# Graph attention in two halves of 64 node rows on two column tiles, its sums laid out by node by a product

## The chip, the cores and the metric

The kernel runs on one core of a Trainium2 chip. A core has five engines with queues of their own: TensorE (PE; its weight loads are listed as PEld), VectorE (DVE), ScalarE (ACT), GpSimd (POOL) and SyncE (SP), which issues most of the plain transfers. The engines meet by semaphores alone. On-chip memory is SBUF (128 partitions) and PSUM (8 banks per partition, 512 fp32 values in each), where TensorE's products land. The metric is the device time of one execution in microseconds (us), the median of several runs.

## The reference

The program computes two layers of a graph network on 12,500 nodes with 256 features, and 212,500 edges sorted by their destination `dst` (each node has a loop to itself, so none is without edges). Layer 0 is a tensor-product convolution, done in a stage of its own that ends near 2299 us and that the change leaves alone, but for two small loads ahead of it. Layer 1 is what matters here:

```
xp    = (x @ lin_w).reshape(N, 8, 32)              # 8 heads of 32 features
a_i, a_j = einsum(xp, att_i), einsum(xp, att_j)    # N x 8 each
alpha = leaky_relu(a_i[dst] + a_j[src], 0.2)       # a score for each edge and head
amax  = segment_max(alpha, dst)                    # over the edges of a node
ex    = exp(alpha - amax[dst])
alpha = ex / (segment_sum(ex, dst)[dst] + 1e-16)
out   = segment_sum(xp[src] * alpha[:, :, None], dst)   # N x 256
out   = elu(layernorm(out) * ln_w + ln_b) + x
x     = layernorm(x + out)
```

## The kernel before

Attention is the phase `ord` (`attend_in_order`). It takes the sorted edges in 119 groups of 1792, and each group as 14 tiles of 128: edge 14p + k of a group lies on partition p in tile k, so a partition holds 14 edges in a row. The nodes of a group's edges lie in a window of 128 rows that begins at the group's first node. A check on the data at run time (`spans`, `fit`) picks this phase; another branch covers data that don't fit it. The work goes in turns of four groups, so that buffers are chosen by a constant.

For one group:

- SP loads the ids (`meta`), then `a_i` of the window's 128 nodes (`ai`), whose row address it first reads from `start_i` into a register; both count 16 on `meta_in`, and GpSimd waits for 32.
- GpSimd issues 14 indirect DMAs (line 2310), one a tile, each of which fetches 128 rows of `xp | a_j` into `xg`. It waits for `agg_done` of the group that used the buffer four groups ago.
- VectorE makes `sel` (line 2560): 128 x 14 x 128 entries, 1 where an edge belongs to a row of the window. TensorE transposes its 14 tiles (`turn_over`, line 2326), four at a time, ScalarE copies them (`sel_t`), and `spread` (line 2337) multiplies each with `ai`, so that every edge has its node's `a_i` in PSUM (`mine`).
- The maximum over a node's edges is a segmented scan. Leaky ReLU is monotone, so the maximum is taken over `a_j` alone. ScalarE copies `a_j` of all tiles into `own` (`take_own`, line 2435). VectorE scans forward and back along a partition's 14 edges in all 8 heads in one instruction (line 2585, `ahead` and `back`; `marks`, on PSUM, holds a large negative number where the node changes, and adds it so that the maximum starts anew). The last value of each partition must go on into the next one: `turn_ends` on TensorE transposes the ends of the 128 partitions, and the marks of those that hold a change anywhere (`broken`), to 8 rows of 128 (lines 2349, 2350), `chain` on VectorE copies the marks back to SBUF (`broken_t`, line 2604) and scans over them (2606, 2608), `spread_chains` transposes back, and `maxima` scans the lines again from the values that came in.
- `logits` (from line 2628) and `exponent` make the scores; `weigh` (line 2741) multiplies the rows by them in four parts of 4, 4, 3 and 3 tiles; `add_up` (line 2378) sums by node: weights `sel`, 128 x 128, moving tile `xg`, 128 x 264, 14 products into one PSUM bank `ord_a` of two.
- A node whose edges lie in two groups is carried over: `hand_on` (lines 2367, 2369) takes the last node's row of the group before out of `agg_s`, `fall` scales it, and one more product adds it to row 0 (line 2421).
- ScalarE copies the sums to `agg_s` (line 2458). Division (`denominators`, `invert`, `divide`), both layer norms and ELU work in place on the PSUM bank.

The order on each engine is written by hand in `turn(i)`: while a group is weighed and summed, the next group's maxima are found and the last one's rows are finished, in between. On VectorE these lie between the four parts of `weigh`, on TensorE between the products of `add_up`.

## Time and profile before

| | |
|---|---|
| median of 3 runs | 4448.03 us (4446.38 to 4452.43) |
| profiled execution | 4454.25 us, span 4452.3 us |
| mean granted TensorE clock | 0.905 of 2.4 GHz |
| TensorE products busy | 3996.4 us (90%) |
| weight loads busy | 2534.7 us (57%), beside the products |
| VectorE busy | 3650.5 us (82%) |
| GpSimd busy | 3246.0 us (73%) |
| ScalarE busy | 1557.2 us (35%) |

The span runs from the first instruction to the last of one profiled execution; its time adds what lies around it. Attention takes its second half, from 2299 us on. The shares are means over both stages. "Busy" on GpSimd counts the issue of an indirect DMA, not the time that its rows need. In the rows further down, `ord_` stands before the names of attention and `sub_` before those of the first stage; an arrow `<-` ahead of an engine or a name says what ended a wait. "issue" is time in which an engine waited for nothing that the profile shows.

### The profile page before, as it was taken

The numbers are of one execution on the slowest core, as the hardware profiler recorded it, in microseconds if no ns is written. First come the engines' busy times: TensorE is split into PE (matmuls) and PEld (weight loads), VectorE is DVE, ScalarE is ACT, GpSimd is POOL, SyncE is SP. The second block draws the span as 40 slices with busy tenths as digits, with TensorE's granted clock in tenths as the row PEclk, the third lists the DMA queues.
The fourth block names the chain that finished last, engine by engine and source line by source line (L and its number), as shares of the span: only waits on it lengthen the run. The fifth ranks groups of instructions, "written<-read, shape, count | busy, mean of one in ns | idle before, by whom it ended". The sixth has DMA issues, their size and how long they took to land. (4 is left out here: it accounts for less than half of the span.)

```text
span 4452.3 us, 108195 instructions
## 1 busy us (share of the span) xinstructions
PE 3996.4 (90%) x29552; PEld 2534.7 (57%) x29552; DVE 3650.5 (82%) x10502; ACT 1557.2 (35%) x3203; POOL 3246.0 (73%) x3381
## 2 busy tenths in 40 slices
PE   6899999999999999999858999999989999889998
PEld 5444444444444444444446767767666676666665
...
GB/s 276 190 200 209 195 210 200 202 205 196 208 199 207 199 198 209 195 208 199 198 129 121 125 123 124 125 123 124 125 123 124 125 123 123 125 124 123 124 124 81
DMA packets 444308, 728.14 MB, mean 164 GB/s; under 512 B 147720, under 2 KB 280154, under 8 KB 444236
## 3 DMA queue, kind: packets, MB, share of 16 engines
...
q14 instruction: 43, 0.35, 0.0%
...
## 5 line engine op out<-in xcount | busy, mean ns | idle before, releaser
L982 POOL DMA_INDIRECT sub_xg<-y_rows,sub_meta x1668 | 1629.7, 977 | 575.0 <-issue 448.6
L2310 POOL DMA_INDIRECT ord_xg<-xpa_rows,ord_meta x1666 | 1595.6, 958 | 510.8 <-issue 462.7
L2378 PE MATMUL ord_a<-ord_xg,ord_sel 128*128 128x264 f32 x3332 | 1146.0, 479 | 118.0 <-DVE ord_xg L2741 117.2
L1032 PE MATMUL sub_a<-sub_mids,sub_sel 128*32 128x128 f32 (+1 forms) x13344 | 908.9, 309 | 177.5 <-DVE sub_mids L1318 174.6
L2378 PEld LDWEIGHTS ord_a<-ord_xg,ord_sel 128*128 128x128 f32 x3332 | 724.6, 239 | 258.1 <-DVE ord_xg L2741 129.4
L1318 DVE TENSOR_TENSOR sub_mids<-sub_w,sub_xg 128x384 f32<-128x384 f32 x1668 | 843.7, 547 | 0.0
L1032 PEld LDWEIGHTS sub_a<-sub_mids,sub_sel 128*32 128x32 f32 x13344 | 409.2, 110 | 600.6 <-DVE sub_mids L1318 308.4
L1313 DVE TENSOR_TENSOR sub_mids<-sub_w,sub_xg 128x256 f32<-128x256 f32 x834 | 351.1, 421 | 319.3 <-DMA sub_xg<-y_rows,sub_meta 246.5
L1012 PE MATMUL sub_w<-sub_fc,sub_ht 64*128 64x256 f32 x3336 | 595.2, 434 | 0.0
L2741 DVE TENSOR_TENSOR ord_xg<-ord_xg,ord_prob 128x1024 f32<-128x1024 f32 x476 | 510.2, 1072 | 0.0
L1298 DVE SCALAR_TENSOR_TENSOR sub_sel<-sub_dve,sub_rel,sub_meta 128x128 f32<-128x128 f32 x1668 | 499.5, 342 | 0.0
L1012 PEld LDWEIGHTS sub_w<-sub_fc,sub_ht 64*128 64x128 f32 x3336 | 254.6, 187 | 350.5 <-issue 323.3
L2337 PEld LDWEIGHTS ord_i<-ord_ai,ord_sel_t 128*128 128x128 f32 x3332 | 442.3, 213 | 7.7
L2444 ACT ACTIVATE ord_sel_t<-ord_s 128x512 f32<-128x512 f32 x476 | 257.4, 541 | 510.4 <-PE ord_s L2326 510.4
L2337 PE MATMUL ord_i<-ord_ai,ord_sel_t 128*128 128x8 f32 x3332 | 431.2, 269 | 0.0
L1186 ACT ACTIVATE sub_agg_s<-sub_a 128x256 f32<-128x256 f32 x556 | 213.0, 383 | 605.0 <-PE sub_a L1032 561.0
L2326 PE MATMUL ord_s<-ident,ord_sel 128*128 128x128 f32 x1666 | 282.6, 288 | 57.5 <-ACT ord_sel_t L2444 56.9
L2326 PEld LDWEIGHTS ord_s<-ident,ord_sel 128*128 128x128 f32 x1666 | 192.7, 146 | 196.8 <-issue 183.3
L1174 ACT ACTIVATE sub_ht<-sub_h 128x384 f32<-128x384 f32 x278 | 136.3, 490 | 468.5 <-PE sub_h L999 463.7
L999 PE MATMUL sub_h<-sub_es,sub_fc 128*128 128x384 f32 x556 | 268.7, 567 | 25.4 <-DMA sub_fc<-in_fc_w_dram 15.3
L2560 DVE TENSOR_TENSOR ord_sel<-ord_rel,ord_dve 128x1792 f32<-128x1792 f32 x119 | 240.6, 2022 | 14.6
L2585 DVE TENSOR_TENSOR_SCAN ord_ahead<-ord_dve,ord_own 128x128 f32<-128x128 f32 x238 | 100.5, 422 | 73.2 <-ACT ord_own L2435 50.5
...
## 6 DMA issues: line engine op xcount, KB each, us to landing
...
ord_xg<-xpa_rows,ord_meta POOLq DMA_INDIRECT x1666
ord_x_rows<-x_rows SPq DMA_DIRECT2D x119, 128.0 KB
out_dram<-ord_res SPq DMA_DIRECT2D x119, 128.0 KB
```

Source lines behind the costliest of these rows:

```text
L982: nc.gpsimd.indirect_dma_start(xg[:, b, k], None, y, bass.IndirectOffsetOnAxis(ids[:, b, 0, k:k + 1], 0))\
L999: nc.tensor.matmul(psum_h[:, 0:HALF_PAIRS * P], fc1[:], es[:, b, part], start=True, stop=True).then_inc(h_done, 1)
L1012: mm = nc.tensor.matmul(psum_w[:, 2 * (u % 2) + h, 0:4 * MUL], ht[part, b, u], fc2[part], start=True, stop=True, skip_group_check=True)
L1032: mm = nc.tensor.matmul(a[ROWS * m:ROWS * (m + 1), 0:w].rearrange("p (q f) -> p q f", f=MUL), sel[:, b, k, m], of, start=(j == 0), stop=(j ...
L1298: a = nc.vector.scalar_tensor_tensor(out=sel[:, b, k], in0=ramp.unsqueeze(1).to_broadcast(shape), scalar=rel[:, b, k:k + 1], in1=ea[:, b, ...
L1313: nc.vector.tensor_tensor(mids[:, d:d + 2, 0::7], w[:, :, 0:2], xg[:, b, 2 * u:2 * u + 2, 0:MUL].unsqueeze(2).to_broadcast([P, 2, 2, MUL]) ...
L1318: a = nc.vector.tensor_tensor(mids[:, d + h, 1:7].rearrange("p (q c) f -> p q c f", q=2), w[:, h, 2:4].unsqueeze(2).to_broadcast(shape), x ...
L2310: nc.gpsimd.indirect_dma_start(xg[:, b, k], None, xpa, bass.IndirectOffsetOnAxis(ids[:, b, k:k + 1], 0))\
L2326: last_mm = nc.tensor.transpose(psum_s[:, k % 4], sel[:, b, k], c["ident"][:])
L2337: last_mm = nc.tensor.matmul(psum_i[:, k * HEADS:(k + 1) * HEADS], sel_t[:, k], ai[:, b], start=True, stop=True, skip_group_check=True)
L2378: mm = nc.tensor.matmul(psum_a[b % 2][:, 0:WIDE], sel[:, b, k], xg[:, b, k], start=(k == 0), stop=(k == TILES - 1 and not has(i, b, -1)), ...
L2741: nc.vector.tensor_tensor(x, x, prob[:, k0:k1].unsqueeze(3).to_broadcast([P, k1 - k0, HEADS, HEAD_DIM]), ALU.mult).then_inc(msg_done, k1 - k0)
```

## The change

Each group of 1792 edges becomes two halves of 896. Half n has the tiles k with k % 2 = n, and edge 7p + j of a half lies on partition p in tile 2j + n. Each half has a window of 64 rows that begins at its own first node.

- `sel` is 128 x 14 x 64, and a transpose takes the tiles of both halves at once: 7 instead of 14, in two turns instead of four. `ai` has the first half's 64 nodes on partitions 0 to 63 in its first 8 columns and the second half's on 64 to 127 in the other 8, with zeros elsewhere, so 7 products of 16 columns replace 14 of 8. SP loads it in two pieces.
- `add_up` has weights of 128 x 64 and sends the halves to two column tiles of TensorE, partitions 0 to 63 and 64 to 127 of a new PSUM bank `ord_c` (two of them). ScalarE copies this to `agg_s`, and a new product `pack_rows` with a table `pack` (`place_rows`, on VectorE) lays the rows out by node in `ord_a`, of which there is now one; it also adds up a node whose edges lie in both halves. Division and all behind it work on that.
- A scan's line is now two of 7 edges with 2 more entries each (144 columns, not 128), and the chain over partitions has 256 links, not 128. Its marks come from a host-made list `att_ends`, the destination at both ends of each link, which SP loads, ScalarE scales (`scale_ends`) and VectorE subtracts (`find_breaks`); the copy of `broken_t`, `any_change` and the transposes of `broken` go.
- On VectorE the divisions and their statistics move from around the second part of `weigh` to behind `chain` and `fall`. The parts are 4, 4, 4 and 2 tiles. `hand_row` lies in the bank of `mine`.
- The preparation before both layers also loads the halves' first and last nodes, checks that each half fits 64 rows, and makes tables of the halves' starts.

The core of the diff:

```diff
 # preparation, SP
+sp.dma_start(half_first[:], io["half_first"].rearrange("(o n) -> o n", o=1)).then_inc(loaded, 16)
+sp.dma_start(half_last[:], io["half_last"].rearrange("(o n) -> o n", o=1)).then_inc(loaded, 16)
...
 # attention, SP: load_meta
+    elif is_pair(g, 0):
+        sp.wait_ge(zeroed, 2)
     sp.dma_start(meta[:, b], ...).then_inc(meta_in[b], 16)
-    at = start_of(g)
-    sp.dma_start(ai[:, b], att[bass.ds(at, WINDOW), HEADS:2 * HEADS]).then_inc(meta_in[b], 16)
+    sp.dma_start(ends[:, b]..., io["att_ends"][bass.ds(g, 1)]...).then_inc(meta_in[b], 16)
+    for n in range(2):
+        at = sp.value_load(c["half_i"][0:1, bass.ds(2 * g + n, 1)], min_val=0, max_val=NODES_PAD)
+        sp.dma_start(ai[HALF_ROWS * n:HALF_ROWS * (n + 1), b, HEADS * n:HEADS * (n + 1)],
+                     att[bass.ds(at, HALF_ROWS), HEADS:2 * HEADS]).then_inc(meta_in[b], 16)
...
 # GpSimd
-wait_alone(pool, meta_in[b], 32 * (i + 1))
+wait_alone(pool, meta_in[b], 64 * (i + 1))
...
 # TensorE: spread, turn_ends, add_up, pack_rows
-for k in range(half * HALF, (half + 1) * HALF):
-    nc.tensor.matmul(psum_i[:, k * HEADS:(k + 1) * HEADS], sel_t[:, k], ai[:, b], ...)
+for j in range(HALF):
+    nc.tensor.matmul(psum_i[:, j * 2 * HEADS:(j + 1) * 2 * HEADS], sel_t[:, j], ai[:, b], ...)
...
-for d, of in enumerate((ahead[:, :, TILES], back[:, :, 1])):
-    nc.tensor.transpose(psum_m[0:HEADS, 2 * d], of, c["ident"][:])
-    last_mm = nc.tensor.transpose(psum_m[0:HEADS, 2 * d + 1], broken[:, d], c["ident"][:])
+for d, of in enumerate((ahead[:, :, :, HALF], back[:, :, :, 1])):
+    for n in range(2):
+        last_mm = nc.tensor.transpose(psum_m[0:HEADS, 2 * d + n], of[:, :, n], c["ident"][:])
...
-mm = nc.tensor.matmul(psum_a[b % 2][:, 0:WIDE], sel[:, b, k], xg[:, b, k], ...)
+j, n = k // 2, k % 2
+mm = nc.tensor.matmul(psum_c[b % 2][HALF_ROWS * n:HALF_ROWS * (n + 1), 0:WIDE], sel[:, b, j, n], xg[:, b, k], ...)
...
+def pack_rows(g, b, first):
+    wait_alone(pe, placed, g + 1)
+    wait_alone(pe, copied, g + 1)
+    if not first:
+        wait_alone(pe, pre_done, g)
+    nc.tensor.matmul(psum_a[:, 0:WIDE], pack[:, b % 2], agg_s[:, b % 2], ...).then_inc(packed, 1)
...
 # TensorE's order within a group, at product k
 if k == 2 and has(i, b, -1):
     hand_on(g, b, not has(i, b, -2))
+    pack_rows(g - 1, (b - 1) % TURN, not has(i, b, -2))
 if k == 2 and more:
     turn_ends(g + 1, False)
-if k in (0, 3, 4, 6) and more:
-    turn_over(g + 1, after, (0, 3, 4, 6).index(k), False)
+if k in (0, 4) and more:
+    turn_over(g + 1, after, k // 4, False)
...
 # ScalarE
+def scale_ends(g, b, i, first):
+    act.wait_ge(meta_in[b], 64 * (i + 1))
+    if not first:
+        act.wait_ge(broke, g)
+    nc.scalar.activation(ends_f[:], ends[:, b], ACT.Copy, scale=NEG).then_inc(ends_scaled, 1)
...
 # VectorE
+nc.vector.memset(ai[:], 0.0).then_inc(zeroed, 1)
 nc.vector.memset(zeros[:], 0.0).then_inc(zeroed, 1)
...
+def place_rows(g, b, first):
+    if not first:
+        dve.wait_ge(packed, g - 1)
+    nc.vector.tensor_scalar(pack[:, b % 2], c["ramp"][:], place[:, bass.ds(g, 1)], None, ALU.is_equal)\
+        .then_inc(placed, 1)
+
+def find_breaks(g):
+    dve.wait_ge(ends_scaled, g + 1)
+    nc.vector.tensor_tensor(broken[:], ends_f[:, :, 1:], ends_f[:, :, 0:CHAIN], ALU.subtract).then_inc(broke, 1)
...
 # VectorE: chain
 dve.wait_ge(ends_turned, g + 1)
-nc.vector.tensor_copy(broken_t[:], psum_m[0:HEADS, 1::2]).then_inc(started, 1)
-dve.wait_ge(started, 2 * g + 2)
+dve.wait_ge(broke, g + 1)
+dve.wait_ge(started, g + 1)
...
 # VectorE: divisions
-dve.wait_ge(copied, g + 1)
-nc.vector.tensor_scalar(inv[:, 0], psum_a[b % 2][:, FEAT:WIDE], SOFTMAX_EPS, None, ALU.add)
+dve.wait_ge(packed, g + 1)
+nc.vector.tensor_scalar(inv[:, 0], psum_a[:, FEAT:WIDE], SOFTMAX_EPS, None, ALU.add)
```

Three places show the order. The first is SyncE's queue where attention begins: the loads for the first group, `ord_meta` and `ord_ai`. Before:

```order
L2247 DMA ord_meta<-in_att_meta_dram 128x56
L2241 TENSOR_LOAD start_i
L2241 ISA x2
L2250 ISA
L2250 DMA ord_ai<-att_rows 128x8
```

And of the changed kernel, for the same group:

```order
L2278 DMA ord_meta<-in_att_meta_dram 128x56
L2280 DMA ord_ends<-in_att_ends_dram 8x514
L2283 TENSOR_LOAD half_i
L2283 ISA x2
L2284 ISA
L2284 DMA ord_ai<-att_rows 64x8
L2283 TENSOR_LOAD half_i
L2283 ISA x2
L2284 ISA
L2284 DMA ord_ai<-att_rows 64x8
```

One more transfer stands in between, and a second register load with its transfer behind; GpSimd's first call waits for all four.

The second is VectorE inside a group, from the first part of the weighting (L2741 before, L2830 now) to the second part's followers; `ord_xg` are the rows being weighted, `ord_a` the sums of the group before, `ord_drop` belongs to the carried row. Before:

```order
L2741 TENSOR_TENSOR ord_xg<-ord_xg,ord_prob 128x4x256
L2651 TENSOR_SCALAR ord_inv<-ord_a 128x8
L2585 SCALAR_TENSOR_TENSOR ord_ahead<-ord_dve,ord_own 128x128
L2585 SCALAR_TENSOR_TENSOR ord_back<-ord_dve,ord_own 128x128
L2657 RECIPROCAL ord_inv<-ord_inv 128x8
L2663 TENSOR_TENSOR ord_a<-ord_a,ord_inv 128x256
L2741 TENSOR_TENSOR ord_xg<-ord_xg,ord_prob 128x4x256
L2670 BN_STATS ord_stats<-ord_a 128x6
L2601 COPY ord_chain_f<-ord_chain_f 8x1
L2604 COPY ord_broken_t<-ord_m 8x256
L2605 ISA
L2606 SCALAR_TENSOR_TENSOR ord_chain_f<-ord_broken_t,ord_chain_f,ord_m 8x128
```

Now:

```order
L2830 TENSOR_TENSOR ord_xg<-ord_xg,ord_prob 128x4x256
L2671 SCALAR_TENSOR_TENSOR ord_ahead<-ord_dve,ord_own 128x144
L2671 SCALAR_TENSOR_TENSOR ord_back<-ord_dve,ord_own 128x144
L2665 TENSOR_TENSOR ord_broken<-ord_ends_f 8x512
L2830 TENSOR_TENSOR ord_xg<-ord_xg,ord_prob 128x4x256
L2687 COPY ord_chain_f<-ord_chain_f 8x1
L2692 SCALAR_TENSOR_TENSOR ord_chain_f<-ord_broken,ord_chain_f,ord_m 8x256
L2695 SCALAR_TENSOR_TENSOR ord_chain_b<-ord_broken,ord_m 8x256
L2809 TENSOR_TENSOR ord_drop<-ord_i,ord_tops 1x8
L2812 TENSOR_SCALAR ord_drop<-ord_drop 1x8
L2740 TENSOR_SCALAR ord_inv<-ord_a 128x8
L2746 RECIPROCAL ord_inv<-ord_inv 128x8
```

The scans stand directly behind the first part now, with the subtraction of the ends behind them, and the four instructions on `ord_inv` and `ord_a` stand behind the chain and the carried row.

The third is TensorE at the start of a group, from its first two messages (L2378, now L2418) on; `ord_m` receives the transposed ends. Before:

```order
L2378 MATMUL ord_a<-ord_xg,ord_sel 128x264 x2
L2367 MATMUL ord_hand_row<-ord_agg_s,ord_hand_col 1x264
L2369 MATMUL ord_hand_row<-ord_tops,ident 1x8
L2349 MATMUL ord_m<-ident,ord_ahead 8x128
L2350 MATMUL ord_m<-ident,ord_broken 8x128
L2349 MATMUL ord_m<-ident,ord_back 8x128
L2350 MATMUL ord_m<-ident,ord_broken 8x128
L2378 MATMUL ord_a<-ord_xg,ord_sel 128x264
```

Now:

```order
L2418 MATMUL ord_c<-ord_xg,ord_sel 64x264 x2
L2406 MATMUL ord_i<-ord_agg_s,ord_hand_col 1x264
L2408 MATMUL ord_i<-ord_tops,ident 1x8
L2431 MATMUL ord_a<-ord_agg_s,ord_pack 128x264
L2386 MATMUL ord_m<-ident,ord_ahead 8x128 x2
L2386 MATMUL ord_m<-ident,ord_back 8x128 x2
L2418 MATMUL ord_c<-ord_xg,ord_sel 64x264 x2
```

The product that lays out the rows stands ahead of the transposes that `chain` on VectorE waits for; there are four of these as before, none of them of `broken`.

## Rows read from the trace of the kernel before

**Rows 1.** The page, part 4: chain that ended last, share of the span by engine.

```profile
PE 23%; DVE 10%; issue 6%; POOL 5%; ACT 2%; DMA 1%; DVEq 0%; POOLq 0%; SPq 0%; ACTq 0%
```

**Rows 2.** Groups of instructions on GpSimd, 2200 to 4452 us: xcount | busy us, mean ns | idle us before, releasers.

```profile
L2310 POOL DMA_INDIRECT ord_xg<-xpa_rows,ord_meta x1666 | 1595.6, 958 | 510.8 <-issue 462.7 <-PE ord_a L2378 44.5 <-DMA ord_ai<-att_rows 3.6
```

**Rows 3.** Timeline of GpSimd, first and last row fetch of attention: start us, us, what.

```profile
2303.36 0.97 POOL L2310 DMA_INDIRECT ord_xg<-xpa_rows,ord_meta  x1 [3.56 <-DMA ord_ai<-att_rows]
...
4405.24 0.96 POOL L2310 DMA_INDIRECT ord_xg<-xpa_rows,ord_meta  x1 [0.30 <-issue]
```

**Rows 4.** Line 2435 (`take_own`), 2460 to 2560 us, then waits of 3000 to 3500 us.

```profile
L2435 ACT ACTIVATE ord_own<-ord_xg x6: 392/396/399, 2470.6 to 2556.7; 128x112 f32<-128x112 f32 x6
...
L2435 ACT ACTIVATE ord_own<-ord_xg x28: 394/402/409, 3013.5 to 3489.0; 128x112 f32<-128x112 f32 x28
  DMA ord_xg<-xpa_rows,ord_meta: 32.2, 21
```

**Rows 5.** Groups of instructions on VectorE, 3000 to 3500 us.

```profile
L2560 DVE TENSOR_TENSOR ord_sel<-ord_rel,ord_dve 128x1792 f32<-128x1792 f32 x29 | 58.6, 2022 | 3.7
...
L2585 DVE TENSOR_TENSOR_SCAN ord_ahead<-ord_dve,ord_own 128x128 f32<-128x128 f32 x57 | 24.1, 423 | 17.1 <-ACT ord_own L2435 15.3
...
L2728 DVE TENSOR_TENSOR ord_carry<-ord_hand_row,ord_shrink 1x256 f32<-1x256 f32 x29 | 12.0, 412 | 23.2 <-ACT ord_shrink L2503 23.2
...
L2604 DVE COPY ord_broken_t<-ord_m 8x256 f32<-8x256 f32 x28 | 11.3, 402 | 0.0
...
L2628 DVE TENSOR_TENSOR ord_raw<-ord_i,ord_xg 128x112 f32<-128x112 f32 x28 | 7.5, 267 | 0.0
...
L2651 DVE TENSOR_SCALAR ord_inv<-ord_a 128x8 f32<-128x8 f32 x28 | 4.5, 162 | 4.7 <-ACT ord_agg_s L2458 4.5
```

**Rows 6.** Timeline of TensorE, start of one group at the high clock.

```profile
3048.11 1.16 PE L2378 MATMUL ord_a<-ord_xg,ord_sel 128*128 128x264 f32 x4
3049.19 0.61 PE L2367 MATMUL ord_hand_row<-ord_agg_s,ord_hand_col 128*1 128x264 f32 x2
...
3050.20 0.61 PE L2378 MATMUL ord_a<-ord_xg,ord_sel 128*128 128x264 f32 x2
```

**Rows 7.** Timeline of TensorE, the same stretch of group 117 at the low clock.

```profile
4409.43 1.04 PE L2367 MATMUL ord_hand_row<-ord_agg_s,ord_hand_col 128*1 128x264 f32 x2
...
4411.04 0.42 PE L2350 MATMUL ord_m<-ident,ord_broken 128*8 128x128 f32 x1
```

**Rows 8.** Timeline of TensorE in the first stage: messages on four column tiles.

```profile
1502.93 1.07 PE L1032 MATMUL sub_a<-sub_mids,sub_sel 128*32 128x128 f32 x16 [1.20 <-DVE sub_mids L1318]
```

**Rows 9.** Busy time by stretch: stretch, us, then each engine, granted clock, DMA.

```profile
3000.00:3500.00 500.00, 461.41 (x2347) 349.41 (x2347) 434.40 (x1279) 217.82 (x430) 379.21 (x397) 0.85 0.46 124
```

**Rows 10.** Timeline of VectorE and GpSimd in the first stage.

```profile
1498.87 1.48 DVE L1329 TENSOR_TENSOR sub_node_rows<-sub_node_rows,sub_loop_odds 128x1280 f32<-128x1280 f32 x1
...
1499.05 2.13 POOL L982 DMA_INDIRECT sub_xg<-y_rows,sub_meta  x1 [0.30 <-issue]
```

**Rows 11.** Timeline of GpSimd and ScalarE: last call of a group, `take_own` behind it.

```profile
3044.74 0.95 POOL L2310 DMA_INDIRECT ord_xg<-xpa_rows,ord_meta  x1 [0.30 <-issue]
...
3047.74 0.40 ACT L2435 ACTIVATE ord_own<-ord_xg 128x112 f32<-128x112 f32 x1
```

**Rows 12.** Timeline at the start of attention: SP's queue and VectorE.

```profile
2299.64 0.34 SPq L2247 DMA_DIRECT2D ord_meta<-in_att_meta_dram  x1
...
2301.02 0.35 SPq L2250 DMA_DIRECT2D ord_ai<-att_rows  x1
...
2301.13 0.28 DVE L2530 MEMSET ord_zeros<- 128x264 f32 x1
```

**Rows 13.** Timeline behind the last rows: sums of 117, divisions of 117 and 118.

```profile
4426.40 0.39 ACT L2458 ACTIVATE ord_agg_s<-ord_a 128x264 f32<-128x264 f32 x1 [4.35 <-PE ord_a L2421]
4426.82 0.17 DVE L2651 TENSOR_SCALAR ord_inv<-ord_a 128x8 f32<-128x8 f32 x1 [2.58 <-ACT ord_agg_s L2458]
...
4436.18 0.13 DVE L2651 TENSOR_SCALAR ord_inv<-ord_a 128x8 f32<-128x8 f32 x1
```

More of the change, by code:

```diff
@@ L67 @@
 ATT_GROUPS = math.ceil(EDGES / GROUP)
+HALF_EDGES = HALF * P
+HALF_ROWS = WINDOW // 2
+HALVES = 2 * GROUPS
 HIDDEN_AT, COPY_AT, ADD_AT = 7, 1, 4
@@ L2148, in attend_in_order @@
         near = meta[:, :, 2 * TILES:].rearrange("p b (d k) -> p b d k", d=2)
-        ai = ph.sb("ai", [WINDOW, TURN, HEADS])
+        ai = ph.sb("ai", [WINDOW, TURN, 2 * HEADS])
+        ends = ph.sb("ends", [HEADS, TURN, 2, CHAIN + 1], I32)
+        ends_f = ph.sb("ends_f", [HEADS, 2, CHAIN + 1])
         xg = ph.sb("xg", [P, TURN, TILES, WIDE])
@@ L2153, in attend_in_order @@
         rel = ph.sb("rel", [P, TILES])
-        sel = ph.sb("sel", [P, TURN, TILES, WINDOW])
-        sel_t = ph.sb("sel_t", [WINDOW, TILES, P])
+        sel = ph.sb("sel", [P, TURN, HALF, 2, HALF_ROWS])
+        sel_t = ph.sb("sel_t", [WINDOW, HALF, P])
         row_no = ph.sb("row_no", [P, 1])
+        place = ph.sb("place", [P, GROUPS])
+        pack = ph.sb("pack", [P, 2, WINDOW])
         step_f = ph.sb("step_f", [P, GROUPS])
@@ L2161, in attend_in_order @@
         change = ph.sb("change", [P, 2, TILES])
-        any_change = ph.sb("any_change", [P, 2])
-        broken = ph.sb("broken", [P, 2, HEADS])
-        own = ph.sb("own", [P, HEADS, LINE])
-        ahead = ph.sb("ahead", [P, HEADS, LINE])
-        back = ph.sb("back", [P, HEADS, LINE])
-        best = ph.sb("best", [P, HEADS, LINE])
-        chain_f = ph.sb("chain_f", [HEADS, 2, P + 1])
-        chain_b = ph.sb("chain_b", [HEADS, P + 1])
-        broken_t = ph.sb("broken_t", [HEADS, 2, P])
+        broken = ph.sb("broken", [HEADS, 2, CHAIN])
+        own = ph.sb("own", [P, HEADS, 2, LINE])
+        ahead = ph.sb("ahead", [P, HEADS, 2, LINE])
+        back = ph.sb("back", [P, HEADS, 2, LINE])
+        best = ph.sb("best", [P, HEADS, 2, LINE])
+        chain_f = ph.sb("chain_f", [HEADS, 2, CHAIN + 1])
+        chain_b = ph.sb("chain_b", [HEADS, CHAIN + 1])
         raw = ph.sb("raw", [P, TILES, 2, HEADS])
@@ L2385, in turn @@
                         pe.wait_ge(ln_in, 32)
-                        nc.tensor.matmul(psum_a[1][:], c["one_row"][:], ln_row[:], start=True, stop=True)\
+                        nc.tensor.matmul(psum_a[:], c["one_row"][:], ln_row[:], start=True, stop=True)\
                             .then_inc(ln_spread, 1)
-                        for q in range(QUARTS):
+                        for q in range(2):
                             turn_over(0, 0, q, True)
                         turn_ends(0, True)
-                        spread(0, 0, 0, 0, True)
                         spread_chains(0, 0)
-                        spread(0, 0, 0, 1, True)
+                        spread(0, 0, 0, True)
                     for b in range(TURN):
@@ L2425, in turn @@
                             pe.nop().then_inc(summed, 1)
+                    if type(i) is int and i > 0:
+                        pack_rows(ATT_GROUPS - 1, (ATT_GROUPS - 1) % TURN, False)
                 in_turns(pe, ATT_GROUPS, TURN, turn)
@@ L2485, in turn @@
                         take_own(0, 0, 0, True)
-                        for q in range(QUARTS):
+                        scale_ends(0, 0, 0, True)
+                        for q in range(2):
                             turn_out(0, q, True)
@@ L2495, in turn @@
                         if has(i, b, -1):
-                            copy_out(g - 1, (b - 1) % TURN)
+                            copy_out(g - 1, (b - 1) % TURN, i if b > 0 else i - 1)
                         if more:
                             take_own(g + 1, after, after_i, False)
-                            for q in range(QUARTS):
+                            scale_ends(g + 1, after, after_i, False)
+                            for q in range(2):
                                 turn_out(g + 1, q, False)
@@ L2706, in elu @@
                     dve.wait_ge(power_done, g + 1)
-                    nc.vector.scalar_tensor_tensor(out=rows_of(b), in0=rows_of(b), scalar=-1.0, in1=power[:],
+                    nc.vector.scalar_tensor_tensor(out=rows, in0=rows, scalar=-1.0, in1=power[:],
                                                    op0=ALU.max, op1=ALU.add).then_inc(elu_done, 1)
@@ L2750, in turn @@
                         norm_weights()
+                        place_rows(0, 0, True)
                         find_ends(0)
+                        find_breaks(0)
                         chain(0, 0, True)
@@ L2778, in turn @@
                             fall(g, b)
+                            denominators(g - 1, before)
+                            invert(g - 1)
+                            divide(g - 1, before)
+                            spreads(g - 1, before, 0)
+                        if past:
                             moments(g - 1, 0)
@@ L2793, in turn @@
                             select(g + 2, (b + 2) % TURN, i + (b + 2) // TURN, not has(i, b, 2 - TURN))
+                        if more:
+                            place_rows(g + 1, after, not past)
                         if more:
@@ L3072, in laid_out, with by_halves @@
     grouped = (GROUPS, P, TILES)
+    def by_halves(v):
+        return v.reshape(GROUPS, 2, P, HALF).transpose(0, 2, 3, 1).reshape(GROUPS, P, TILES)
+    chain = (GROUPS, 2 * P, HALF)
+    chain_ends = np.stack([
+        np.concatenate([dst_before.reshape(chain)[:, 0:1, 0], dst.reshape(chain)[:, :, HALF - 1]], axis=1),
+        np.concatenate([dst.reshape(chain)[:, :, 0], dst_after.reshape(chain)[:, -1:, HALF - 1]], axis=1)], axis=1)
     def split(v, fill):
```

252 lines of the change are left out of this document (149 added, 103 removed).

## The prediction

> **What bounds the kernel now.** The page's chain gives TensorE 23% and GpSimd 5% [rows 1], which reads as a TensorE bound; I checked it against the engine that fetches the rows. Attention issues 1666 indirect DMAs on GpSimd, 14 for each of 119 groups. The row that groups them has 958 ns each and 510.8 us of idle time, of which 462.7 is put down to no one [rows 2]: it is there ahead of every call. First and last call start 2101.88 us apart [rows 3], over 1665 steps 1.262 us each, so 14 are 17.67 us and 119 groups 2103 us. 0.958 and a gap of 0.30 already make 1.26; nothing is left for waits. The 44.5 us put down to TensorE [rows 2] are gaps of the usual 0.30 in which a semaphore happened to move. So a group takes 17.67 us whatever TensorE does.
>
> The other engines follow closely. At 2470 to 2557 us they are behind the rows, and `take_own` starts five groups in 86.1 us, 17.2 each: that is their own pace. At 3000 to 3500 us ScalarE waits in 21 of 28 groups for rows to land [rows 4]. What the change can gain in the middle of the stage is therefore nothing; what it can lose begins when the others need more than 17.67, or when a GpSimd call takes longer.
>
> **The change part by part: VectorE's round.** From the 17.2 I take the wait for `shrink`, 23.2 us over 29 = 0.80, and that for the copied sums, 4.7 over 28 = 0.17 [rows 5]: 16.2 of work. The first has TensorE's four transpose turns ahead of it, now two, and five instructions more between drop and carry; the second goes, since the divisions move behind the chain.
> - Selection: 1792 elements take 2022 ns, 112 take 267 [rows 5]: 1.045 ns an element and 150 fixed. 896 are 1086: -0.94.
> - The copy of `broken_t` (402 ns [rows 5]) goes, with the semaphore from it to the scan: -0.44. Two short ones in `prepare` go; by the shortest row here, 162 ns [rows 5], of which half hides behind the next: -0.2.
> - `find_breaks`, 512 elements by the same line, 685 ns, 0.60 of it exposed; `place_rows`, 128 elements, 284 ns, 0.20 exposed: +0.80.
> - Four scans grow from 128 to 144 columns. A scan has 423 ns for 128 [rows 5]; with 150 fixed that is 2.13 ns a column: +0.14. The two chain scans go from 128 to 256: +0.27 each, +0.54.
> - Division and its statistics now stand back to back, each waiting for the full length of the one before (256 elements, 0.42 us by the line above) where it used to overlap or stand apart: +0.3. The parts 4+4+3+3 become 4+4+4+2: 0.
> Sum +0.2: 16.4 us, plus what VectorE waits for TensorE.
>
> **The new wait.** `turn_ends` stands behind `hand_on` as before and now behind `pack_rows` too; `chain` on VectorE waits for it, and behind `chain` everything else of VectorE. From the first part's end VectorE needs `find_ends` 0.72, `find_breaks` 0.60 and the second part 1.13 (the line for 1024 elements less overlap) = 2.45 to get there. TensorE needs: start 0.1; two messages; `hand_on` and transposes; the pack. At 2.4 GHz the four passes of two messages run 3048.11 to 3049.19, and all up to the next message is 2.1 [rows 6], 0.22 a pass. At 1.2 GHz `hand_on` starts at 4409.43 and the last transpose ends at 4411.46: 2.03, with 0.46 a pass [rows 7]. Two messages on two column tiles should take two passes' time, not four: in the first stage 16 passes on four column tiles, twelve of 128 and four of 256 columns, take 1.07 us [rows 8], where 2560 columns in a row at 0.22 per 264 would be 2.1. So the path is 0.1 + 0.45 + 1.1 + 0.45 = 2.1 at the high clock, wait 0; and 0.1 + 0.92 + 2.03 + 0.92 = 4.0 at the low one, wait 1.55. VectorE's round is 16.4 to 18.0 us. TensorE now has pauses where 12 passes at the low clock stood (the stage's granted share is 0.85 [rows 9], with spread's small matmuls just before each fall), and I expect most groups to start low but a third or so partly high: wait 1.0, round 17.4. Below 17.67 by 0.25: hidden. TensorE's own load even all low is 14 passes' time of messages (6.4), 14 + 14 small ones, hand, pack, carry 0.9 each, about 15: no bound.
>
> **GpSimd's call.** One more thing can move it. In the first stage a VectorE addition of two SBUF tiles runs 1498.87 to 1500.35, and the call that starts in it at 1499.05 takes 2.13 us, not 0.96 [rows 10]: it ends about as if held until 0.13 us before the addition's end. `find_breaks` is such an instruction (`ends_f` twice from SBUF), the only new one of length. A call that starts in its first 0.555 us is held for the rest. If the phase were random: 0.555²/2/1.262 = 0.12 us a group, 14.5 in all; bounds 0 and 0.555 a group (66). The phase isn't random while VectorE waits for rows: the last call of a group starts at 3044.74, `own` at 3047.74 [rows 11], 3.00 later; `find_breaks` would start 0.40 + 0.72 on, at 4.12 and lie open until 4.68, while calls start at 3.79 and 5.05. It falls between. I take 1.5 us for groups out of step.
> The Trainium skill, "SBUF — State Buffer", section "SBUF: two separate sides", says that an operation of VectorE with two SBUF inputs and a GpSimd operation that reads SBUF exclude each other for the whole instruction. The trace agrees but for the 0.13; by the page's full length the random case is 0.685²/2/1.262 = 0.19 a group, 22 us.
>
> **Start of attention.** Before, SP issues meta at 2299.64 and ai at 2301.02, so a row address costs 1.38 - 0.34 = 1.04 ahead of its DMA, and the first call follows at 2303.36 [rows 3, 12]. Now SP waits for the memsets up to `zeros`, which ends at 2301.41 [rows 12] and gets 0.4 later by wider chain tiles and `ai`: +2.2. The ends' DMA +0.35, the second ai 1.04 + 0.35: together +4.0 (3 to 5), in full on GpSimd's path. POOL waits for 64, so for the last of them; later groups have whole rounds to hide these. In the first stage two more issues stand ahead of x: +0.5 (0 to 1), the rest lies beside its transfers. The selection of windows per half and the table of `place` are once, beside loads.
>
> **End.** Once the last rows are in, the others set the time. Before, 117's sums are copied at 4426.40 and the last group's divisions start at 4436.18 [rows 13], 16 before the end. There TensorE runs its last six messages of 117 at the low clock, 12 x 0.46 = 5.5 us, and ScalarE and VectorE wait for their sum, 4.35 and 2.58 us [rows 13]; on column tiles these 5.5 are under 3. But VectorE then sets the pace with its own round, and each finish needs the pack (0.9 at the low clock and two semaphores) ahead of its divisions, twice. I estimate 3 won and 2 lost: -1 (-4 to +3).
>
> **Sum**, against the profiled execution's 4454.25 (span 4452.3 and 1.95 around): +0.5 +4.0 +1.5 -1 = +5.0. That execution lies 6.2 above the median of 4448.03, so the forecast is 4453.
>
> **Rivals.**
> - VectorE's round passes 17.67 us. It decides once the mean wait at `chain` is over 1.27 us: TensorE at 1.2 GHz on that path in over four fifths of the groups, or another 0.27 us that I missed. For it: the low path at 4408 us [rows 7] and the thinner load. Against: high-clock groups, and time in hand. All low, 18.0: 0.33 x 118 = +39, 4492. Typical, +0.15 a group: 4471. Slower.
> - The hold: `find_breaks`, or `leaky` and `below` at a new phase, meets calls at random or locked: 0.12 a group, 4453 - 1.5 + 14.5 = 4466, and up to 0.3 locked, 4488. For it rows 10, against it rows 11. By the page's full length 4474. Slower.
> - The chain view is right and TensorE holds GpSimd: up to 44.5 us come back, 4409. Against: rows 2 and 3 leave 1.262 us a call with nothing over. Faster.
> - The halves don't fit and the other branch runs: the longest half spans 56 of 64 rows in this data, by count, so no.
>
> **How the numbers follow.** Forecast 0.56, slower round 0.24, hold 0.15, chain view 0.05. What a measurement of this kernel tells from no change is 0.2%, 8.9 us. The forecast's terms (-4 to +12) leave it within that 0.9 of the time, else slower. Same: 0.56 x 0.9 + 0.05 of the small ends of the two slow cases = 0.55; slower: 0.05 + 0.35 = 0.40; faster 0.05. The range 4445 to 4482 takes in most of both slow cases; the forecast's own is 4446 to 4460.
>
> **What the profile after would show.** Right: GpSimd calls still 1.262 us apart with the same mean 958; first call near 2307.9; ScalarE's `own` idle for rows in more groups than now; selection near 1.09 us; TensorE's busy share down to about 70% and its granted clock below 0.85 in this stage. Wrong: calls of over 1 us beside `find_breaks` (the hold); idle of `chain`'s scan on TensorE of over 1.2 us a group and GpSimd idle on `agg_done` (the round); or calls closer together than 1.26 (none of this).

## The result, and the profile after

| | before | changed |
|---|---|---|
| median of 4 runs | 4447.20 us (4446.16 to 4452.43) | 4486.85 us (4482.70 to 4490.04) |
| profiled execution, its span | 4454.25, 4452.3 | 4485.26, 4483.3 |
| TensorE clock, mean | 0.905 | 0.827 |
| instructions | 108,195 | 105,153 |

The ratio is 1.0085, 95% interval 1.0073 to 1.0096: 39.65 us slower. The range on record ended at 4482, so the time lies above it, and in size near the first rival (VectorE's round passes 17.67 us; chance 0.24). Ratios here and below leave out slow executions, one each in e1, e2 and e7 (5096.95, 4646.14 and 4517.12 us), which the medians count.

First, what GpSimd did. Below are the group of its row fetches over all of attention in the changed kernel, and then the first and the last of them on its timeline (start us, us):

```profile
L2346 POOL DMA_INDIRECT ord_xg<-xpa_rows,ord_meta x1666 | 1622.8, 974 | 515.3 <-issue 472.5 <-PE ord_c L2418 34.7 <-DMA ord_ai<-att_rows 8.0
```

```profile
2304.43 0.97 POOL L2346 DMA_INDIRECT ord_xg<-xpa_rows,ord_meta  x1 [8.04 <-DMA ord_ai<-att_rows]
...
4433.51 0.96 POOL L2346 DMA_INDIRECT ord_xg<-xpa_rows,ord_meta  x1 [0.30 <-issue]
```

Against [rows 2, 3], first and last call are 2129.08 us apart, not 2101.88. The 27.2 between are all in the calls' own duration, 1622.8 us busy in place of 1595.6; the idle time grew by 4.5, which is the first call's (8.04 for 3.56). Someone who stops here takes the second rival of the prediction, the hold, for the cause: calls are longer, so the kernel is longer. The stretch of 500 us in the middle says otherwise. Below are its row of all engines (us, then each engine's busy time, granted clock, DMA share and GB/s), then groups on VectorE, then one on TensorE:

```profile
3000.00:3500.00 500.00, 370.03 (x1814) 184.22 (x1810) 426.18 (x1228) 195.28 (x391) 380.99 (x391) 0.68 0.47 123
```

```profile
L2634 DVE TENSOR_TENSOR ord_sel<-ord_rel,ord_dve 128x896 f32<-128x896 f32 x28 | 30.4, 1087 | 3.6
...
L2692 DVE TENSOR_TENSOR_SCAN ord_chain_f<-ord_broken,ord_chain_f,ord_m 8x256 f32<-8x256 f32 x28 | 20.6, 734 | 49.1 <-PE ord_m L2386 49.1
L2665 DVE TENSOR_TENSOR ord_broken<-ord_ends_f 8x512 f32<-8x512 f32 x28 | 18.3, 654 | 0.0
```

```profile
L2431 PE MATMUL ord_a<-ord_agg_s,ord_pack 128*128 128x264 f32 x56 | 35.0, 728 | 0.0
```

The selection takes 1.087 us, as forecast. But VectorE now idles 49.1 us in 28 groups, 1.75 a group, at the chain's scan (L2692), where it waits for the transposes of the ends. In [rows 5] the instruction ahead of that scan, the copy of `broken_t`, had no idle time; the waits for `own` and `shrink` are gone in exchange. The stretch's granted clock is 0.68, against 0.85 in [rows 9], with TensorE busy 74% of it in place of 92%.

One such wait in full: TensorE's timeline from the last transposes of `sel` (L2362) and the first message of a group (L2418) on, then VectorE's beside it.

```profile
3036.70 1.08 PE L2362 MATMUL ord_s<-ident,ord_sel 128*128 128x128 f32 x4 [0.34 <-DVE ord_sel L2634]
3041.07 1.15 PE L2418 MATMUL ord_c<-ord_xg,ord_sel 128*64 128x264 f32 x4 [3.29 <-DVE ord_xg L2830]
3042.15 1.04 PE L2406 MATMUL ord_i<-ord_agg_s,ord_hand_col 128*1 128x264 f32 x2
3042.98 0.24 PE L2408 MATMUL ord_i<-ord_tops,ident 128*1 128x8 f32 x2
3043.16 1.25 PE L2431 MATMUL ord_a<-ord_agg_s,ord_pack 128*128 128x264 f32 x2
3044.20 0.63 PE L2386 MATMUL ord_m<-ident,ord_ahead 128*8 128x128 f32 x2
3044.62 0.63 PE L2386 MATMUL ord_m<-ident,ord_back 128*8 128x128 f32 x2
```

```profile
3041.65 0.65 DVE L2665 TENSOR_TENSOR ord_broken<-ord_ends_f 8x512 f32<-8x512 f32 x1
3042.23 1.20 DVE L2830 TENSOR_TENSOR ord_xg<-ord_xg,ord_prob 128x1024 f32<-128x1024 f32 x1
3043.36 0.13 DVE L2687 COPY ord_chain_f<-ord_chain_f 8x1 f32<-8x1 f32 x1
3045.30 0.73 DVE L2692 TENSOR_TENSOR_SCAN ord_chain_f<-ord_broken,ord_chain_f,ord_m 8x256 f32<-8x256 f32 x1 [1.80 <-PE ord_m L2386]
```

The first product follows 3.29 us of idle time, and everything up to the last transpose's end at 3045.25 runs at the low of the two clock levels: 4.18 us. VectorE is ready at 3043.50. The pack of 1.25 and the messages stand on this path and not beside it. It is the same in every group: from group 5 to 109 the path takes 3.79 to 4.19 us, 4.13 in the mean, and starts at the low level each time. The pack's 56 passes in the stretch have a mean of 728 ns; two of them take 1.25 us here and 0.71 at the high clock (e5, below). The chain of waits of this stretch is VectorE, TensorE, VectorE, without GpSimd or a transfer in it:

```profile
3039.89 1.13 DVE ord_xg L2830
3041.03 0.04 issue
3041.07 1.15 PE ord_c L2418 x4
3042.22 0.97 PE ord_i L2406 x2
3043.19 0.04 PE ord_i L2408 x2
3043.23 1.18 PE ord_a L2431 x2
3044.40 0.87 PE ord_m L2386 x4
3045.27 0.03 issue
3045.30 0.73 DVE ord_chain_f L2692
```

From group to group the chain's scan starts 17.91 us apart (mean over groups 5 to 110; 17.63 before). So two readings compete. **A:** VectorE's round with its wait sets the pace; **B:** GpSimd's longer calls set it, and VectorE follows. Their periods are equal in this trace, 17.91 us, which is why it can't decide.

The start of attention in the changed kernel:

```profile
2296.24 0.48 DVE L2585 MEMSET ord_dve<- 128x512 f32 x1 [8.93 <-PEq L874]
...
2298.04 0.28 DVE L2594 MEMSET ord_zeros<- 128x264 f32 x1
...
2298.34 0.34 SPq L2278 DMA_DIRECT2D ord_meta<-in_att_meta_dram  x1
...
2300.14 1.92 SPq L2284 DMA_DIRECT2D ord_ai<-att_rows  x2
```

SP issues `meta` only behind the memset of `zeros`, and the second `ai` later still. Here are the terms of the 31.0 us between the two spans. Attention's entry (VectorE's first memset) gives -3.58, 2296.24 for 2299.82; the way from there to GpSimd's first call +4.65, 8.19 for 3.54; first to last call +27.2; and what lies behind the last call +2.7, 49.8 for 47.1. The median moved by 8.6 more than the spans did: the profiled execution of before lies 7 above its median, and that of after 1.6 below its own.

### The profile page after: what moved, and what is told of

Read it like the earlier page. It is cut to its first block and busy times, and to the rows that moved or that the text cites. A ratio compares the mean times of both kernels' runs of the same rounds, so it can differ in the third digit from the quotient of the medians.

```text
span 4483.3 us, 105153 instructions
## 1 busy us (share of the span) xinstructions
PE 3626.3 (81%) x27531; PEld 1858.0 (41%) x27531; DVE 3656.1 (82%) x10393; ACT 1488.7 (33%) x3084; POOL 3271.9 (73%) x3382
## 5 line engine op out<-in xcount | busy, mean ns | idle before, releaser
L2346 POOL DMA_INDIRECT ord_xg<-xpa_rows,ord_meta x1666 | 1622.8, 974 | 515.3 <-issue 472.5
L2418 PE MATMUL ord_c<-ord_xg,ord_sel 128*64 128x264 f32 x3332 | 675.7, 510 | 543.2 <-DVE ord_xg L2830 539.1
L2418 PEld LDWEIGHTS ord_c<-ord_xg,ord_sel 128*64 128x64 f32 x3332 | 214.5, 166 | 762.6 <-DVE ord_xg L2830 641.5
L2830 DVE TENSOR_TENSOR ord_xg<-ord_xg,ord_prob 128x1024 f32<-128x1024 f32 x476 | 508.6, 1069 | 0.0
L2504 ACT ACTIVATE ord_sel_t<-ord_s 128x512 f32<-128x512 f32 x238 | 126.1, 530 | 794.6 <-PE ord_s L2362 794.6
L2692 DVE TENSOR_TENSOR_SCAN ord_chain_f<-ord_broken,ord_chain_f,ord_m 8x256 f32<-8x256 f32 x119 | 87.4, 734 | 202.2 <-PE ord_m L2386 202.0
L2362 PE MATMUL ord_s<-ident,ord_sel 128*128 128x128 f32 x833 | 214.4, 399 | 23.9 <-ACT ord_sel_t L2504 18.2
L2375 PEld LDWEIGHTS ord_i<-ord_ai,ord_sel_t 128*128 128x128 f32 x1666 | 212.4, 205 | 50.9 <-issue 48.5
L2375 PE MATMUL ord_i<-ord_ai,ord_sel_t 128*128 128x16 f32 x1666 | 222.6, 275 | 0.9
L2362 PEld LDWEIGHTS ord_s<-ident,ord_sel 128*128 128x128 f32 x833 | 133.2, 199 | 182.1 <-issue 182.1
L2530 ACT ACTIVATE ord_low<-ord_a,ord_below_one 128x256 f32<-128x256 f32 x119 | 56.3, 473 | 376.4 <-DVE ord_a L2790 376.4
```

Source lines behind the costliest of these rows:

```text
L2346: nc.gpsimd.indirect_dma_start(xg[:, b, k], None, xpa, bass.IndirectOffsetOnAxis(ids[:, b, k:k + 1], 0))\
L2362: last_mm = nc.tensor.transpose(psum_s[:, n], sel[:, b, j].rearrange("p s r -> p (s r)"), c["ident"][:])
L2375: last_mm = nc.tensor.matmul(psum_i[:, j * 2 * HEADS:(j + 1) * 2 * HEADS], sel_t[:, j], ai[:, b], start=True, stop=True, skip_group_check= ...
L2418: mm = nc.tensor.matmul(psum_c[b % 2][HALF_ROWS * n:HALF_ROWS * (n + 1), 0:WIDE], sel[:, b, j, n], xg[:, b, k], start=(j == 0), stop=(j == ...
L2830: nc.vector.tensor_tensor(x, x, prob[:, k0:k1].unsqueeze(3).to_broadcast([P, k1 - k0, HEADS, HEAD_DIM]), ALU.mult).then_inc(msg_done, k1 - k0)
```

## The experiments

Each kernel ran on one chip beside the kernel before, whose medians there were 4451.3 to 4452.4, 4 to 5 us above the 4447.20 of the result. Ratios are to that. Differences in us are to the changed kernel's 4486.85, which was measured beside the 4447.20, so they are uncertain by those 4 to 5 us.

**e1, the pack behind the transposes.**

```diff
     hand_on(g, b, not has(i, b, -2))
-    pack_rows(g - 1, (b - 1) % TURN, not has(i, b, -2))
 if k == 2 and more:
     turn_ends(g + 1, False)
+if k == 2 and has(i, b, -1):
+    pack_rows(g - 1, (b - 1) % TURN, not has(i, b, -2))
```

> On TensorE the product that lays out the rows (pack_rows) stands behind the four transposes of turn_ends instead of ahead of them; nothing else differs from the changed kernel. Theory A (the round of VectorE and TensorE sets the pace; VectorE waits 1.75 us a group at the chain's scan for a path of 4.2 us on TensorE at 1.2 GHz): 1.18 us of pack leave the path, the wait falls to about 0.6 and the round to 16.7, below the 17.67 of GpSimd's calls, so the rows bound again: GpSimd's first to last call back from 2129 to about 2102 to 2110 us, median 4455 to 4466. Theory B (the longer GpSimd calls, 27 us in all beside the subtractions of two SBUF operands, are the cause, and VectorE only follows): the calls stay at a mean of 974 ns and the time at 4487, +-4.

Measured: 4458.77 us, ratio 1.0012 (1.0003 to 1.0021). GpSimd's calls over all of attention, and VectorE's scans from 3000 to 3500 us:

```profile
L2346 POOL DMA_INDIRECT ord_xg<-xpa_rows,ord_meta x1666 | 1593.3, 956 | 515.1 <-issue 462.1 <-PE ord_c L2418 45.1 <-DMA ord_ai<-att_rows 7.9
```

```profile
L2672 DVE TENSOR_TENSOR_SCAN ord_ahead<-ord_dve,ord_own 128x144 f32<-128x144 f32 x56 | 25.6, 456 | 37.8 <-ACT ord_own L2488 36.8
L2693 DVE TENSOR_TENSOR_SCAN ord_chain_f<-ord_broken,ord_chain_f,ord_m 8x256 f32<-8x256 f32 x29 | 21.3, 735 | 4.0
```

28.1 us came back from the order of one product. The wait moved from the chain (49.1 to 4.0) to `own`, that is to the rows, for which VectorE waits 1.3 us a group again. (Not all of this is slack: the path on TensorE still takes 3.34 us in the mean, and VectorE has 2.45 of work beside it.) The calls are at 956 ns without an instruction on VectorE having been changed, so `find_breaks` being there doesn't lengthen them by itself. This fits A. It doesn't exclude B, since the new order also moves `find_breaks` against the calls; e2 and e9 separate the two.

**e2, the second SBUF operands taken away.** `find_breaks` writes one element, and `below` has a constant for the maximum. The kernel so leaves out the breaks in the chain and the maximum in the scores.

```diff
-nc.vector.tensor_tensor(broken[:], ends_f[:, :, 1:], ends_f[:, :, 0:CHAIN], ALU.subtract)
+nc.vector.memset(broken[0:1, 0, 0:1], 0.0)
...
-nc.vector.tensor_tensor(below[:], leaky[:, :, 0], leaky[:, :, 1], ALU.subtract)
+nc.vector.tensor_scalar(below[:], leaky[:, :, 0], 0.0, None, ALU.add)
```

> Both instructions beside which GpSimd's calls were longer lose their second SBUF operand: find_breaks becomes a memset of one element (the breaks in the chain are left out), and `below` is the score plus 0 instead of the score less the maximum. The path through TensorE is untouched. Theory B (the holds are the cause): calls back to 957 ns, 27 us gained, median about 4460. Theory A (the round of 17.9 us sets the pace; the holds only keep GpSimd in step with it): find_breaks' 0.6 us turn into wait at the chain (1.75 to about 2.35 us), the round stays at 17.8 to 17.9, GpSimd runs ahead and then idles for agg_done in place of the holds, median 4480 to 4488.

Measured: 4483.23 us, ratio 1.0067 (1.0054 to 1.0080). The group on GpSimd, the chain's scan, and GpSimd's last call:

```profile
L2346 POOL DMA_INDIRECT ord_xg<-xpa_rows,ord_meta x1666 | 1600.9, 961 | 516.2 <-issue 468.3 <-PE ord_c L2418 39.3 <-DMA ord_ai<-att_rows 8.6
```

```profile
L2692 DVE TENSOR_TENSOR_SCAN ord_chain_f<-ord_broken,ord_chain_f,ord_m 8x256 f32<-8x256 f32 x28 | 20.6, 734 | 65.1 <-PE ord_m L2386 65.1
```

```profile
4414.81 0.96 POOL L2346 DMA_INDIRECT ord_xg<-xpa_rows,ord_meta  x1 [0.30 <-issue]
```

21.9 of the 27.2 us went from GpSimd's calls, and 3.6 from the time (8 by the two ratios). B needed most of the 27. The 0.6 us of `find_breaks` turned into wait, 65.1 over 28 = 2.33 a group; the round is 17.86. GpSimd is done at 4414.81, 19 us earlier than in the changed kernel, but the span ends at 4478.9: 64 us behind its last call, not 50. It ran ahead and nothing came of it. Calls were still held, 45 of them by over 20 ns, 7.1 us in all. 44 of these had begun in the first 0.2 us of `leaky`, which has two SBUF operands too and was left as it is; the expectation named `below`, which stands behind it, and that was a misreading.

**e3 and e5, TensorE kept busy ahead of the first message.**

```diff
+if k == 0:
+    for _ in range(14):    # e5: 7
+        nc.tensor.matmul(psum_c[b % 2][:, 384:512], c["ident"][:], c["ident"][:],
+                         start=True, stop=True, skip_group_check=True)
```

> Fourteen products of the identity with itself (128 columns, into unused columns of the bank that the next sums use) stand on TensorE ahead of a group's first message, where it idles 3.3 to 3.9 us. Theory A with the clock as its cause: they keep TensorE at 2.4 GHz, so that messages, hand_on, pack and transposes take about 2.1 us and not 4.2, VectorE's wait at the chain goes from 1.75 to under 0.3, and the time to 4455 to 4466. Theory A without the clock (the path is long by its products alone, or the filler is not enough to raise the clock): wait and time stay, 4487 or some more. Theory B: 4487.

Measured: 4553.63 us, ratio 1.0242 (1.0229 to 1.0255): slower by 67. No theory had said that. TensorE's timeline shows why:

```profile
3014.19 4.58 PE L2463 MATMUL ord_c<-ident 128*128 128x128 f32 x28
3018.70 0.67 PE L2418 MATMUL ord_c<-ord_xg,ord_sel 128*64 128x264 f32 x4
```

An fp32 product is two passes, so 14 are 28, and 4.58 us don't fit into 3.3 of idle time. What stands behind them did run at the high clock (0.67 for 1.15). So e5 has half as many:

> As e3_warm with seven filler products in place of fourteen (in e3 each took 0.22 us at 2.4 GHz and 0.43 at 1.2, and all of them stood on the path: 4.4 us of filler where 3.6 were idle). Theory A with the clock as its cause: seven end before the first message is ready, TensorE is at 2.4 GHz in most groups there, its path takes 2.3 us (so in e3) and not 4.2, the wait at the chain falls under 0.5 us a group: 4457 to 4466. If seven don't hold the clock, the path stays at 1.2 GHz in most groups: 4475 to 4490.

Measured: 4463.23 us, ratio 1.0029 (1.0019 to 1.0038). The same path, and VectorE's wait:

```profile
3013.09 2.62 PE L2463 MATMUL ord_c<-ident 128*128 128x128 f32 x14
3015.64 0.67 PE L2418 MATMUL ord_c<-ord_xg,ord_sel 128*64 128x264 f32 x4
...
3016.81 0.71 PE L2431 MATMUL ord_a<-ord_agg_s,ord_pack 128*128 128x264 f32 x2
3017.36 0.38 PE L2386 MATMUL ord_m<-ident,ord_ahead 128*8 128x128 f32 x2
3017.57 0.38 PE L2386 MATMUL ord_m<-ident,ord_back 128*8 128x128 f32 x2
```

```profile
L2696 DVE TENSOR_TENSOR_SCAN ord_chain_f<-ord_broken,ord_chain_f,ord_m 8x256 f32<-8x256 f32 x29 | 21.3, 735 | 12.0 <-PE ord_m L2386 10.3
```

First message to last transpose is 2.31 us here, not 4.18 (over groups 5 to 109 the mean is 2.60, not 4.13), the wait is 0.41 us a group, and 23.6 us came back with the same order and seven products more. The clock is the cause of the path's length; the price that I had for the high clock, 2.1, was near.

**e4, the divisions where they stood before.**

```diff
 weigh(g, b, 0)
+denominators(g - 1, before)
 find_ends(g + 1)
 find_breaks(g + 1)
+invert(g - 1)
+divide(g - 1, before)
 weigh(g, b, 1)
+spreads(g - 1, before, 0)
 chain(g + 1, after, False)
 fall(g, b)
-denominators(g - 1, before)
-invert(g - 1)
-divide(g - 1, before)
-spreads(g - 1, before, 0)
```

> The divisions and their statistics stand on VectorE where they stood in the kernel before: denominators behind the first part of the messages, invert and divide behind the ends, statistics behind the second part; all else is as changed. Theory A (VectorE waits for whatever TensorE has ahead): denominators now wait for the pack, which ends 3.1 us after the first part, and find_ends and TensorE's transposes come behind it; about 1.4 to 1.8 us a group more than now, 4650 to 4700 in all. Theory B: VectorE has room, no more than 10 us.

Measured: 4657.40 us, ratio 1.0461 (1.0446 to 1.0476). VectorE behind the first part, in one group:

```profile
3006.75 0.17 DVE L2740 TENSOR_SCALAR ord_inv<-ord_a 128x8 f32<-128x8 f32 x1 [3.43 <-PE ord_a L2431]
3006.83 0.45 DVE L2671 TENSOR_TENSOR_SCAN ord_ahead<-ord_dve,ord_own 128x144 f32<-128x144 f32 x1
```

The round is 19.38 us, 1.46 more, times 118 = 173; measured +170.6. With a pack on TensorE ahead of them the divisions had to move: that part of the change repairs what another part brings.

**e6, VectorE's wait filled with its own work.** TensorE's order is left alone.

```diff
 weigh(g, b, 1)
+weigh(g, b, 2)
 chain(g + 1, after, False)
...
 moments(g - 1, 0)
-weigh(g, b, 2)
```

> On VectorE the third part of the messages (1.07 us, no operand from TensorE) stands ahead of the chain instead of behind the divisions' statistics; TensorE's order and its path are as in the changed kernel. Theory A (it is VectorE's idle wait for the path that costs, not the path itself): the wait falls from 1.75 to 0.7 us, the round from 17.9 to about 16.85, below GpSimd's 17.67: 4456 to 4466, as in e1. If the path bounded by itself (TensorE's round), the time stays at 4487.

Measured: 4456.69 us, ratio 1.0013 (1.0004 to 1.0022). The scans of VectorE:

```profile
L2671 DVE TENSOR_TENSOR_SCAN ord_ahead<-ord_dve,ord_own 128x144 f32<-128x144 f32 x57 | 26.0, 456 | 38.1 <-ACT ord_own L2487 37.1
L2692 DVE TENSOR_TENSOR_SCAN ord_chain_f<-ord_broken,ord_chain_f,ord_m 8x256 f32<-8x256 f32 x29 | 21.3, 735 | 4.0
```

The path on TensorE is as long as in the changed kernel (the pack's mean is 727 ns), and 30.2 us came back. It wasn't the path that cost time but the engine that stood still for it.

**e7, e1 with an earlier start; e8, with e6 as well.**

```diff
-elif is_pair(g, 0):
-    sp.wait_ge(zeroed, 2)
 sp.dma_start(meta[:, b], ...)
-    .then_inc(meta_in[b], 16)
+    .then_inc(ids_in[b], 16)
+if is_pair(g, 0):
+    sp.wait_ge(zeroed, 2)
...
-wait_alone(pool, meta_in[b], 64 * (i + 1))
+wait_alone(pool, ids_in[b], 16 * (i + 1))
```

On VectorE the selection and the marks wait for `ids_in` too; the others wait for 48 on `meta_in`, not 64.

> e1 (pack_rows behind turn_ends) and an earlier start: the ids count on a semaphore of their own, on which alone GpSimd, the selection and the marks wait, and SP issues them ahead of its wait for the memsets. GpSimd's first call comes about 2.6 us behind VectorE's first memset, not 8.2: e1's time less 5 to 6 us, that is within 0.1% of the kernel before, on either side. If the start's cost of 4.65 us isn't the reason why e1 is still 0.12% behind the kernel before, it stays 5 us behind.

Measured: 4450.74 us, ratio 1.0000 (0.9990 to 1.0009). At the start of attention:

```profile
2299.17 0.34 SPq L2277 DMA_DIRECT2D ord_meta<-in_att_meta_dram  x1
...
2299.35 0.48 DVE L2587 MEMSET ord_dve<- 128x512 f32 x1 [8.80 <-PEq L874]
...
2301.57 0.99 POOL L2347 DMA_INDIRECT ord_xg<-xpa_rows,ord_meta  x1 [2.08 <-DMA ord_meta<-in_att_meta_dram]
```

The first call comes 2.22 us behind the memset, not 8.19, and 8.0 of e1's time went. That is 2 more than the 6.0 of the start; the runs of one kernel differ by more than that.

> e7 with e6's order as well (third part of the messages ahead of the chain). Under theory A GpSimd's calls bound already in e7, so nothing comes back in the middle; only behind the last call, where VectorE's own rounds count, two rounds could be some 0.7 to 1 us shorter each: 4448 to 4451, 0 to 3 us under e7. If a shorter round still gave time in the middle of the stage, it would be 4440 or less.

Measured: 4449.97 us, ratio 0.9997 (0.9988 to 1.0006). The round stays at 17.64 us, so more slack on VectorE gives nothing. Neither version can be told from the kernel before, and none of the kernels beat it: 1666 calls of 1.26 us are in all of them.

**e9, the pack twice.**

```diff
+nc.tensor.matmul(psum_a[:, 0:WIDE], pack[:, b % 2], agg_s[:, b % 2], start=True, stop=True, ...)
 nc.tensor.matmul(psum_a[:, 0:WIDE], pack[:, b % 2], agg_s[:, b % 2], start=True, stop=True, ...)
```

> pack_rows issues its product twice, both ahead of turn_ends; all else is the changed kernel. Theory A with a slope of one: 1.1 us at 1.2 GHz on the path in each of 118 groups, less nothing, since there is no slack left at 17.9: 4487 + 124 to 130 = 4611 to 4617. If longer GpSimd calls or another resource shared the pace, less than half of that.

Measured: 4577.71 us, ratio 1.0283 (1.0267 to 1.0298), that is +91, below the 124 to 130 of the expectation and above the half of it that stood for a shared pace. The chain's scan and the two products, then GpSimd's calls over all of attention:

```profile
L2694 DVE TENSOR_TENSOR_SCAN ord_chain_f<-ord_broken,ord_chain_f,ord_m 8x256 f32<-8x256 f32 x27 | 19.8, 734 | 67.7 <-PE ord_m L2386 67.7
```

```profile
L2431 PE MATMUL ord_a<-ord_agg_s,ord_pack 128*128 128x264 f32 x54 | 33.6, 727 | 0.0
...
L2433 PE MATMUL ord_a<-ord_agg_s,ord_pack 128*128 128x264 f32 x54 | 28.0, 620 | 0.0
```

```profile
L2346 POOL DMA_INDIRECT ord_xg<-xpa_rows,ord_meta x1666 | 1607.7, 965 | 585.7 <-issue 453.0 <-PE ord_c L2418 85.6 <-DMA ord_ai<-att_rows 47.1
```

The wait is 2.51 us a group, 0.76 more, and the round 18.67, 0.76 more; times 118 that is 90: all of the added wait is in the time. What was off is the price: a second product with the same weights adds 0.88 us at the low clock, not 1.1, and some later transposes already saw the high clock (the path is 4.92 us in the mean, 0.79 more). GpSimd's calls are 15.1 us shorter in all than in the changed kernel, and it idles 70.4 us more. The kernel is slower with shorter calls, which B can't give.

## Why the prediction was wrong

- **The bound before.** Right. GpSimd's 1.26 us a call is there again as soon as the others keep up (e1, e6, e7, e8: rounds of 17.63 to 17.64), and no freed time on TensorE or VectorE shortened anything.
- **VectorE's own work.** I had 16.4 us; the round of 17.91 less the wait of 1.75 is 16.2. Selection, scans and `find_breaks` (0.654 for 0.685) came as worked out.
- **The new wait: here it failed.** The place and both ends were right: low clock 4.0 us and a wait of 1.55 forecast, 4.18 and 1.75 measured; high clock 2.1 forecast, 2.31 in e5. The step that failed is "I expect most groups to start low but a third or so partly high: wait 1.0, round 17.4. Below 17.67 by 0.25: hidden". All groups start low. I took the mix of clocks from a kernel in which TensorE was busy 92% of the stretch, although the change itself takes work away ahead of just this place. `hand_on` shows it by its passes of 264 columns (L2367, now L2406): under 0.4 us in 193 of 236 before, 0.5 or more in all 236 of the changed kernel, and under 0.4 in 193 again in e5. The level doesn't fall in the 3.3 us without work ahead of the first message: the transposes at 3036.70, ahead of that gap, take 1.08 us for four, which is the low level, and so do those of groups 5 to 109 without exception, in e3 and e5 too. But nothing runs in the gap, and the path starts low. With e3's products in it the path took 2.31 to 2.32 us in all of these groups. With 1.75 in place of 1.0, and 16.2 in place of 16.4, the round is 17.9, and (17.91 - 17.67) x 118 = 28 us. The rival "VectorE's round passes 17.67" named the point, 1.27 us of wait, and its price for all groups low, 4492; measured 4486.85. Of that rival's two signs the wait came; GpSimd waiting for `agg_done` did not, since the holds kept it in step. It shows where the round is longer still, as in e9.
- **GpSimd's call.** The longer calls came, 27 us of them where I had 1.5, but as an effect. Where VectorE waits for rows they are all but absent (3 calls of 1666 longer by over 20 ns in e1, 8 in e6), as the phases of [rows 11] said. Where its round is longer than GpSimd's, GpSimd gains on it by a fraction of a microsecond a group until calls begin inside `find_breaks` or `leaky`, which have two SBUF operands, is held there, and so keeps VectorE's pace. A call that fell into `find_breaks`, and its neighbours:

```profile
3060.10 0.66 DVE L2665 TENSOR_TENSOR ord_broken<-ord_ends_f 8x512 f32<-8x512 f32 x1
```

```profile
3058.89 0.96 POOL L2346 DMA_INDIRECT ord_xg<-xpa_rows,ord_meta  x1 [0.30 <-issue]
3060.15 1.44 POOL L2346 DMA_INDIRECT ord_xg<-xpa_rows,ord_meta  x1 [0.30 <-issue]
```

  In 119 groups 27 calls begin in the first 0.1 us of `find_breaks` and are 0.49 us longer, with 0.61 of it left; 92 begin early in `leaky` and are 0.17 longer, with 0.30 left. Both fit the 0.13 us of the first stage. Of 314 calls that began inside `weigh`, whose `prob` lies in PSUM, with over 0.14 us of it left, none was longer. A call that had begun before such an instruction was not longer, but for one by 0.04. The Trainium skill, "SBUF — State Buffer", section "SBUF: two separate sides", says that whichever of the two starts first has the ports for its whole instruction. The trace agrees for GpSimd's side but for the 0.12; VectorE's instructions that began inside a call show no delay (`find_breaks` has 654 ns in all phases), which that rule would have had.
- **Start.** Forecast +4.0, measured +4.65 from the memset to the first call. The first stage's +0.5 can't be seen: attention's entry lies between 2296 and 2304 us in kernels that don't differ ahead of it.
- **End.** Forecast -1 (-4 to +3), measured +2.7, none of it in the finish: from the last chain's scan to the end it is 40.3 us, before 40.1. It is VectorE's distance behind GpSimd, from a group's first call to its chain's scan 26.3 us for 23.4, and belongs to the round.

One point stays open: 39.65 us in the medians against 34.6 from the terms (4.65 + 27.2 + 2.7). The kernel before had 4451.3 to 4452.4 in the three later sets of 15 to 24 runs, and 4486.85 lies 34.5 to 35.5 above these. That suggests that the median of four runs before was low by chance; it isn't shown, as the changed kernel has four runs alone.
